# Fewer columns resampled by TensorE products, more by gathers, in a deformable convolution between two Fourier transforms

**Profiler page.** One profiled execution on the slowest core, in us unless ns is written; L12 is line 12 of the kernel. 1 busy time (PEld: TensorE's weight loads), 2 busy tenths in 40 slices (PEclk: granted clock), 3 DMA queues, 4 the chain that ended last, 5 costly groups with the idle time before them and its releaser, 6 DMA issues.

```text
span 8064.2 us, 112264 instructions
## 1 busy us (share of the span) xinstructions
PE 6281.0 (78%) x35346; PEld 3002.2 (37%) x35346; DVE 5015.0 (62%) x7933; ACT 3074.5 (38%) x6013; POOL 4762.9 (59%) x4612
## 2 busy tenths in 40 slices
PE   3588868888788887788868888788886888778875
PEld 2333323344333443344433343334343344333333
DVE  3477756676556665666665667556665666676751
ACT  2344323334333443334433344343433334333432
POOL 0277766655666565665656665666556666477760
PEclk7799989988889888999889988899898998999987
DMA  2222222122321222222222222222222222221220
GB/s 83 67 69 65 65 76 59 52 65 61 82 56 52 69 64 75 56 63 61 68 68 56 75 54 64 69 57 74 57 65 65 58 74 57 68 68 52 66 65 22
DMA packets 412186, 512.86 MB, mean 64 GB/s; under 512 B 304076, under 2 KB 314096, under 8 KB 404960
## 3 DMA queue, kind: packets, MB, share of 16 engines
q0 software_dynamic: 147456, 302.28, 14.3%
q1 hardware_dynamic: 264118, 203.08, 9.8%
HBM read 375.28 MB, written 116.50 MB: 61 GB/s over the span
## 4 chain that ended last, share of the span: by engine, by line
PE 58%; DVE 19%; issue 8%; ACT 8%; POOL 5%; DMA 1%; DVEq 1%; another core or an unknown queue 0%; SPq 0%; ACTq 0%; POOLq 0%
PE pair L1048 26%; PE ps_acc L1022 6%; POOL gath L624 5%; PE ring L986 5%; PE ring L905 4%; ACT prod L1280 3%; PE ps_def L1069 3%; DVE gath L1624 3%; DVE prod L1612 3%; ACT u L1080 3%; DVE gath L1629 2%; PE ring L950 1%; PE ring L867 1%; PE ring L878 1%; PE ps_x L1005 1%
## 5 line engine op out<-in xcount | busy, mean ns | idle before, releaser
L624 POOL DMA_INDIRECT gath<-table_d,idx_all x4608 | 4762.7, 1034 | 3065.6 <-issue 1572.6
L1048 PE MATMUL pair<-clamp_x,tab 128*128 128x392 f32 (+1 forms) x6912 | 3254.1, 581 | 968.8 <-DVE prod L1612 959.5
L1612 DVE SCALAR_TENSOR_TENSOR prod<-prod,pair 128x392 f32<-128x392 f32 (+1 forms) x3456 | 1932.9, 569 | 2046.1 <-PE pair L1048 1954.7
L1280 ACT ACTIVATE prod<-ps_y,y_bias 128x392 f32<-128x392 f32 (+1 forms) x3456 | 1772.3, 596 | 2660.6 <-PE ps_acc L1022 2418.0
L1048 PEld LDWEIGHTS pair<-clamp_x,tab 128*128 128x128 f32 x6912 | 1313.3, 211 | 2460.8 <-DVE prod L1612 1582.1
L1624 DVE TENSOR_TENSOR gath<-gath,wgt 128x1152 f32<-128x1152 f32 x512 | 692.3, 1352 | 333.2 <-DMA gath<-table_d,idx_all 327.9
L1080 ACT ACTIVATE u<-ring 128x448 f32<-128x448 f32 (+7 forms) x1376 | 605.9, 479 | 715.3 <-PE ring L950 188.8
L1022 PE MATMUL ps_acc<-prod,w_samp 128*32 128x392 f32 (+1 forms) x6912 | 776.7, 522 | 6.5 <-DVE prod L1612 6.5
L1600 DVE TENSOR_SCALAR clamp_x<-ps_x 128x392 f32<-128x392 f32 (+1 forms) x864 | 489.9, 567 | 21.0 <-PE ps_x L1005 21.0
L986 PE MATMUL ring<-u,w 128*32 128x392 f32 x5120 | 439.2, 498 | 11.0 <-ACT u L1080 11.0
L905 PE MATMUL ring<-u,w_off 128*64 128x448 f32 (+1 forms) x2048 | 426.1, 514 | 20.7 <-ACT u L1080 20.7
(11 more groups left out here) (155 smaller groups left out, 4211.0 us busy)
## 6 DMA issues: line engine op xcount, KB each, us to landing
gath<-table_d,idx_all POOLq DMA_INDIRECT x4608
table_d<-u SPq DMA_DIRECT2D x192, 210.0 KB
point_d<-u SPq DMA_DIRECT2D x32, 406.0 KB
u<-point_d SPq DMA_DIRECT2D x32, 406.0 KB
u<-in_x SPq DMA_DIRECT2D x8, 1568.0 KB
x_d<-u SPq DMA_DIRECT2D x8, 1568.0 KB
xg_d<-u SPq DMA_DIRECT2D x8, 1568.0 KB
u<-xg_d SPq DMA_DIRECT2D x32, 392.0 KB
```

Source lines behind the costliest of these rows:

```text
L624: pool.indirect_dma_start(gath[:, k % BUFS, n * CELL:(n + 1) * CELL], None, table_d[:, :], bass.IndirectOffsetOnAxis(idx_all[:, k, n:n + 1 ...
L1048: nc.tensor.matmul(bank[:, 0:size], tab[:, b * NB + br, j * 128:(j + 1) * 128], clamp_x[:, s % 2, 0:size], start=True, stop=True)\
L1280: nc.scalar.activation(prod[:, s % 2, j, 0:size], ps_y[:, 0:size], ACT.Relu, bias=y_bias[:, j:j + 1]).then_inc(relu_ready, 1)
L1612: v.scalar_tensor_tensor(rows, rows, 1.0, bank[:, 0:size], ALU.min, ALU.mult)\
```

**Timings so far.**

| | us |
|---|---|
| median of 3 runs | 8056.27 (8053.16 to 8058.39) |
| the profiled execution's own time | 8066.06 |
| its span | 8064.2 |
| TensorE (PE) busy | 6281.0 (78%) |
| VectorE (DVE) busy | 5015.0 (62%) |
| GpSimd (POOL) busy | 4762.9 (59%) |
| ScalarE (ACT) busy | 3074.5 (38%) |
| mean granted TensorE clock | 0.889 of full speed |

**Task.**

```python
xf = jnp.fft.rfft2(x, axes=(2, 3)); amp = jnp.abs(xf); pha = jnp.angle(xf)
# deform_conv, once for amp and once for pha:
offset = conv2d(x, wp, 1) + bp[None, :, None, None]      # 2 x 9 offsets for each pixel
p = p0 + p_n + offset                                    # 9 places for each pixel
...
xo = g_lt * gather(qltx, qlty) + g_rb * gather(qrbx, qrby) \
   + g_lb * gather(qltx, qrby) + g_rt * gather(qrbx, qlty)   # bilinear, 4 corners
return conv2d(xo, wc, 1, stride=KS)                      # 9 taps x 32 channels
...
xr = jnp.abs(jnp.fft.irfft2(out_c, s=(H, W), axes=(2, 3)))
return conv2d(xr, w0, s0 // 2) + b0[None, :, None, None]
```

**Patch.** Image 3 gives up its second batch: 7 instead of 14 of its columns go by products (36 instead of 43 of 116 in all), and 80 columns by gathers: 4480 pixels, which is 35 x 128 with no padding. A quad has then 5 batches and 90 units, and 70 slots. Buffers and sets are seven each, so a quad has ten sums of seven slots instead of eight of eight (the small products are 224 columns wide instead of 256). `KEEP` goes from 60 to 66, so that four slots are again left over. The list of `order` comes out anew from these numbers; its cost estimates are unchanged. In the setup one constant is loaded into another tile, because the seven buffers have no room for it, and the write of zeros behind the last pixel is dropped.

```diff
-DENSE = {2: (0, 7, 14, 21, 29), 3: (0, 7, 14)}
+DENSE = {2: (0, 7, 14, 21, 29), 3: (0, 7)}
...
-BUFS = 8
-SETS = 8
+BUFS = 7
+SETS = 7
...
-KEEP = 60
+KEEP = 66
...
+        u_late = u[:, 9200:12000]
...
-        raw_sel = setup[:, TY * CELL + 2 * n_w + n_p:TY * CELL + 2 * n_w + n_p + NB * TAPS * 129]
+        raw_sel = u_late[:, 0:NB * TAPS * 129]
...
-            pad = (128 * T - QPX)
-            sp.dma_start(off_d[:, QPX:, :], zeros[0:NB * pad, 0:OFF]).then_inc(setup_out, 16)
-            sp.wait_ge(setup_out, 48)
+            assert 128 * T == QPX
+            sp.wait_ge(setup_out, 32)
```

**Estimate beforehand.** First and last quads were taken as GpSimd-bound, middle quads as alternating between TensorE and VectorE. Prologue 333 + first 882 + 6 x 906 + last 840 + end 235 = 7726 us of span, hence 7718 us; range 7560 to 7930.

**Outcome.** Change in run time: -2.3%.

The changed kernel takes 7874.95 us (median of 4 runs, 7866.48 to 7878.26) against 8055.24 for the kernel before: a ratio of 0.9774, 95% interval 0.9757 to 0.9791, faster by 2.3%. The forecast was 7718 us, 4.2% faster; the range 7560 to 7930 holds the result.

What follows compares the result with a forecast made beforehand.

Steps and rivals of the forecast that it cites:

- The last quad: Last quad, bound by GpSimd's issue: grows from 768 to 840 us; removed products give nothing there.
- The units: Middle quad, 18 units removed: ten at 6.0 us, eight at 4.1, together -93 us; ends -51 and -117.
- The slots: Middle quad, six slots added, all in product-heavy stages where VectorE has room: +9 us, ends 0 and 18.
- the sums: Middle quad, ten sums of seven slots instead of eight of eight: +3.4 us.
- the last stage: `fft1` step 3, no units, slots standing on gathers: six slots instead of five, +8 us, ends 0 and 12.
- Does GpSimd allow it: Middle quad: GpSimd needs 840 of 906 us, leaving 66 for pacing waits against 215 before; nothing added.
- the lead of three slots: Gathers run three slots ahead, worth 36 us; covers the tightest stretch, `back0` steps 1 to 3, short some 25 us.
- GpSimd's work: Gathers with their gaps, per quad: 768 us for 64 slots becomes 840 us for 70.
- the rule of the Trainium skill: Gather delays count with VectorE's two-port operations: 54 more gathers cost 67 us a quad instead of 72, total 7708.
- GpSimd did not take over: Rival, middle quads: GpSimd's 840 us and pacing waits add; 1055 us a quad, total 8612 if all stay; chance 0.09.
- The clock rival: Middle quads: fewer units lower TensorE's clock 0.89 to 0.84, 947 us a quad, total 7964; shares 0.17 with others.
- The sign that the prediction named: Product-heavy stages: a clock column falling below 0.9 would show that the clock rival holds.

Runs made afterwards that it cites:

- e4_units_out: Kernel before with 90 instead of 108 units a quad, seven columns of image 3 not computed, 64 slots kept: 7443 us, ratio 0.9237.
- e3_65gathered: Changed kernel without the gathers of 5 of 70 slots a quad, VectorE's and TensorE's work unchanged: 7796 us.

**Why the prediction was right, and where it was short.**

**The views that named the bounds were right.** The last quad is GpSimd's: forecast 840, measured 834. The first: 882 and 863. It kept 26 us of pacing waits, where I had kept 42. The end came to 230 instead of 235, the first gather to 339 instead of 333.

**The units: right in sum, with some luck.** -93 and -4 were forecast for a middle quad, -95 measured with pacing and -94 without. The runs don't part the two prices, 6.0 us in product-heavy stages and 4.1 in chain stages. The 5.38 us under them are too high: TensorE's busy time fell by 87.5 us in e4_units_out (788.7 to 701.2), 4.9 us a unit at most. Busy times of groups overlap, so they can't be added up: those of all of TensorE's groups in the middle quad of before make 885.7 us, and it was busy 788.7. That the sum fits is in part luck.

**The slots: the term that was mis-sized.** "VectorE has room and a slot costs only where TensorE wants a bank meanwhile": I took +9 for the six slots, +3.4 for the sums and +8 for the last stage, 20 in all. Alone they cost 7 (or -7 without pacing), but in the list with 90 units 47 (888 to 935), or 38 without pacing. I priced both parts against the list of before and added them; the runs show that they don't add, by 40 to 45 us a middle quad. Even the upper end that I gave, 18 + 3.4 + 12 = 33, lies below.

**Does GpSimd allow it: right in the mean, wrong at the end.** It had the capacity (e3_65gathered). But the lead of three slots, which I let cover every stretch, did not cover all: six slots in the middle waited (22 us, which cost some 2) and the last four (36 us), 57 us in all where 30 to 50 were named. The size was right even so: I had charged 8 us more at the end, and pacing costs 8 us more than it did before (30 against 22).

**GpSimd's work.** 840 us a quad were forecast. The first and the last quad have 837 and 834, which is +69 and +66. By the rule of the Trainium skill that the prediction weighed ("SBUF — State Buffer", "SBUF: two separate sides"), delays come with VectorE's operations and the added gathers cost 67: these two quads agree. In the middle quad it is 664.6 + 630 x 0.30 = 854, +85, since the mean gather grew from 1.034 to 1.055 us. That came with the units taken out, not with the slots: e4_units_out has 612.8 us busy for its 576 gathers, 1.064 us each, and from there the slots add 51.8 us busy and 16 of gaps, 68 as by the rule. Why gathers take longer beside fewer units is not shown. In the earlier trace rows a second operation of VectorE, which the row doesn't show, stands beside the rest of the long gather:

```profile
416.46 1.79 DVE L1387 TENSOR_SCALAR u<-u 128x3136 f32<-128x3136 f32 x1
```

**The rivals.** GpSimd did not take over: 81 us of waits were left of 215, where 122 would have been needed. The clock rival holds in part: the granted clock of a middle quad went from 0.89 to 0.88, not to 0.84. Busy time times granted clock over the ten stages is 708 us of 788.7 busy before and 636.5 of 721.2 after, 0.897 and 0.883: some 12 of the 29 us, by the same estimate as above. But it isn't the mechanism that the rival named, fewer units: with the units out alone the middle quad was granted 0.90, and it fell to 0.88 only with the slots in as well. The same quad of e4_units_out:

```profile
2900.60:3788.00 887.40, 701.16 (x4066) 339.31 (x4066) 578.26 (x900) 345.93 (x673) 612.82 (x576) 0.90 0.28 71
```

The sign that the prediction named, a clock below 0.9 in a product-heavy stage, is there too; the stage from `back1` step 1 to step 2, before and after:

```profile
3427.40:3488.10 60.70, 53.30 (x267) 32.13 (x269) 35.80 (x56) 33.77 (x55) 39.24 (x40) 0.94 0.16 43
```

```profile
3345.60:3406.90 61.30, 53.73 (x287) 31.65 (x288) 33.18 (x50) 29.39 (x44) 44.64 (x44) 0.86 0.18 48
```

By the list it has two units fewer, one slot and one sum more, and it was as long as before. The rule of the Trainium skill ("TensorE: Matmul & The Clock Gate", "What's actually happening") that activity releases the slow clock agrees with the whole quad before and after, where the share of busy time fell from 80 to 77% and the clock with it; the stage above (88% both times) and e4_units_out (79% at 0.90) don't show it.

**What stays open.** That units and slots together leave over 40 to 45 us a middle quad is shown, with pacing and without, and, without it, that they are waits for banks and a lower clock. Which places in the list make them is not: the one place that I tried was not it. All four lists differ at many places, as `order` distributes everything anew, and no run here held the list fixed while units or slots alone were varied. The slots' half also holds seven buffers and ten sums of seven; what these do by themselves among 90 units was not run.

**What to carry to other kernels.**

When two engines share work by a list that is written anew for each split, price the two halves together: the halves measured here were worth -95 and +7 us, and together -48. An engine whose share is 59% can still be the bound of some stages, and busy time by stretch shows which; there the work that is moved to it costs its full price. A pacing wait that was set for one split should be looked at again for another: taken away here, it was worth 2.4% before and 2.8% after.

**What the runs showed of the hardware that I had not expected.**

A new wait of VectorE, 142 us in all, could be taken away at no gain, as it came back as waits for TensorE. And gathers that are issued early did no harm: with up to seven slots in flight, a mean gather on GpSimd took 1.063 us in the middle quad, 1.055 with pacing, and the kernels were faster in each of the four pairs (before, the two halves, both).
